# A feed-forward loop with its work reordered on TensorE, ScalarE and VectorE

### What does this kernel compute?

```python
x = x + _layernorm(attention(_layernorm(x)))
xf = _layernorm(x)                       # input of the feed-forward part, 1024 columns
logits = _gelu(xf @ router_w1 + router_b1) @ router_w2 + router_b2    # 8 experts, best 2 taken
v, integrated = zeros, xf
for _ in range(2):                       # two iterations
    ctx = concatenate([integrated, v])
    shared_ctrl = _gelu(ctx @ shared_w1 + shared_b1) @ shared_w2 + shared_b2    # 64 -> 3072
    ctrl = _experts(ctx, idx, expert_w1, ...)                         # 64 -> 3072 for each of the 2
    # a, b, g = split(ctrl); v_next = sigmoid(a)*v - softplus(b)*(x - mu); x_next = x + 0.1*sigmoid(g)*v_next
    # x_next, v_next: weighted sums of the shared and the two routed results
    halt = _sigmoid(_gelu(integrated @ halt_w1 + halt_b1) @ halt_w2 + halt_b2)
    integrated = integrated + halt * (x_next - integrated)
    v = v + halt * (v_next - v)
refined = _gelu(integrated @ refine_w1 + refine_b1) @ refine_w2 + refine_b2     # 1024 -> 2048 -> 1024
x = x + _layernorm(xf + integration_weight * refined)
```

### What does the change do?

Six things are moved, and no arithmetic is changed. `finish_sum` of the refinement's first block goes three full-width operations earlier in `second`. The flips of block 0 (`v0`, `i0`) go ahead of `part_e` on TensorE, and the copy of `v0` ahead of it on ScalarE. The two halting tiles of the next group's "A" go from behind `part_d` of block 0 to behind the flips of block 1, and its router logits behind them. The halting pass of the next group (`halt(g + 1, 0)`) goes between the tiles of "C". The pieces go behind other rounds (`spread_b`, `spread_d`). On ScalarE, `residual_in(g, 1)` goes from behind round 2 to behind round 5 of `part_b`.

```diff
...
                 route_gelu(a, 0)
+                halt_gelus(a, 0, "A")
                 gelus(a, 0, "A")
...
 
+    HALT_TILES, REST_TILES = (0, 1), (3, 4, 5, 6, 2)
     count_tiles(0, "R", (0, 1))
-    count_tiles(0, "A", ORDER)
+    count_tiles(0, "A", HALT_TILES)
+    count_tiles(0, "A", REST_TILES)
     for name, engine in (("lg", "v_x"), ("oh", "v_x"), ("m0", "a_x"), ("m1", "a_x"), ("m2", "a_x"), ("m3", "a_x"),
...
+
+    halts = [(0, 0)] + [h for g in range(NG) for h in ((g + 1, 0), (g, 1)) if h[0] < NG]
 
...
 
-    def first_layers(t, g, kind, rhs):
-        for i in ORDER:
+    def first_layers(t, g, kind, rhs, order):
+        for i in order:
             if i < 2:
...
 
-    def part_a(t, g):
-        first_layers(t, g, "A", [xfTv[:, kc, :] for kc in range(8)])
+    def part_a(t, g, order):
+        first_layers(t, g, "A", [xfTv[:, kc, :] for kc in range(8)], order)
 
...
 
+        spread_b = {1: (0, 1), 2: (1, 2), 3: (3, 3), 4: (6, 1), 5: (7, 1), 6: (8, 3), 7: (11, 1), 8: (12, 1), 9: (13, 3)}
+        spread_d = {2: (0, 2), 3: (2, 3), 4: (5, 3), 9: (8, 2), 12: (10, 3), 13: (13, 3)}
+
...
 
-                if g >= 2 and 1 <= 6 * b + k < 9:
-                    pieces_f(g - 2, 1, 2 * (6 * b + k - 1), 2)
+                if g >= 2 and 1 <= 6 * b + k < 10:
+                    pieces_f(g - 2, 1, *spread_b[6 * b + k])
 
...
                     halt(g, 1)
-                if g >= 1 and b == 0 and k >= 6:
-                    pieces_f(g - 1, 0, (0, 2, 5)[k - 6], (2, 3, 3)[k - 6])
-                if g >= 1 and b == 1 and k < 4:
-                    pieces_f(g - 1, 0, 8 + 2 * k, 2)
+                if g >= 1 and 9 * b + k in spread_d:
+                    pieces_f(g - 1, 0, *spread_d[9 * b + k])
                 if g + 1 < NG and b == 0 and k >= 5:
...
             part_b(g, 1)
-            if g >= 1:
-                part_e(g - 1)
             t.wait_ge(sem["v_k"], kop(g, 0, 0, "ib"))
...
             flip(g, "i0", IB[0])
+            if g >= 1:
+                part_e(g - 1)
             if g + 1 < NG:
                 route_tiles(t, g + 1)
-                route_logits(t, g + 1)
             t.wait_ge(sem["v_k"], kop(g, 0, 1, "ib"))
...
             flip(g, "v1", VB[1])
+            if g + 1 < NG:
+                part_a(t, g + 1, HALT_TILES)
+                route_logits(t, g + 1)
             for name in ("i1", "v1"):
                 t.wait_ge(sem[left(g, name)[0]], left(g, name)[1])
-            first_layers(t, g, "C", [intTv[:, kc, :] for kc in range(8)] + [vTv[:, kc, :] for kc in range(8)])
+            both = [intTv[:, kc, :] for kc in range(8)] + [vTv[:, kc, :] for kc in range(8)]
+            first_layers(t, g, "C", both, REST_TILES)
+            if g + 1 < NG:
+                halt(g + 1, 0)
+            first_layers(t, g, "C", both, HALT_TILES)
             part_d(g, 0)
             if g + 1 < NG:
-                part_a(t, g + 1)
+                part_a(t, g + 1, REST_TILES)
             part_d(g, 1)
-            if g + 1 < NG:
-                halt(g + 1, 0)
         pieces_f(NG - 2, 1, 0, 16)
...
+
+    def halt_gelus(a, g, kind):
+        if kind == "C" and g + 1 < NG:
+            a.wait_ge(sem["t_x"], pass_made[g + 1, "h0"])
         for c in range(2):
...
         def halt(g, it):
-            a.wait_ge(sem["v_hc"], 2 * g + it + 1)
+            a.wait_ge(sem["v_hc"], halts.index((g, it)) + 1)
             hl = (hl0, hl1)[it]
...
                     halt(g, 0)
-                if b == 1 and k == 2:
+                if b == 1 and k == 5:
                     residual_in(g, 1)
...
             load_table(AF.Gelu)
+            turned(g, "v0", vTv, 0)
             if g >= 1:
                 part_e(g - 1)
-            turned(g, "v0", vTv, 0)
             turned(g, "i0", intTv, 0)
...
             turned(g, "v1", vTv, 1)
+            if g + 1 < NG:
+                halt_gelus(a, g + 1, "A")
             gelus(a, g, "C")
+            halt_gelus(a, g, "C")
             load_table(AF.Softplus)
...
             if g > 0:
-                v.wait_ge(sem["a_h"], 2 * g + it)
+                v.wait_ge(sem["a_h"], 2 * g - 1 + it)
             v.tensor_copy((hl0, hl1)[it], xbank(g, name)[:, 0:2]).then_inc(sem["v_x"], 1)
...
             v.tensor_tensor(M, M, sa1, ALU.add).then_inc(sem["v_k"], 1)
+            if b == 1 and g >= 1:
+                finish_sum(2 * (g - 1), bank(4, 2))
             v.wait_ge(sem["a_c"], 2 * r + 18)
...
             v.tensor_tensor(M, M, T[5], ALU.add).then_inc(sem["v_k"], 1)
-            if b == 1 and g >= 1:
-                finish_sum(2 * (g - 1), bank(4, 2))
             done("A2")
...
             first(g, 1)
+            empty(g, "i1", intTv[:, :, 128:256])
             if g + 1 < NG:
                 route_in(g + 1)
-            empty(g, "i1", intTv[:, :, 128:256])
-            if g + 1 < NG:
                 route(g + 1)
+                halt(g + 1, 0)
             masked(g, 1)
...
             second(g, 1)
-            if g + 1 < NG:
-                halt(g + 1, 0)
         finish_sum(2 * (NG - 2) + 1, bank(4, 2))
...
         done = RING
-        e.wait_ge(sem["t_g"], tile_no[0, "A", 1] + 1)
+        e.wait_ge(sem["t_g"], tile_no[0, "A", 2] + 1)
         load_tokens(e, 1)
...
             if g + 2 < NG:
-                e.wait_ge(sem["t_g"], tile_no[g + 1, "A", 1] + 1)
+                e.wait_ge(sem["t_g"], tile_no[g + 1, "A", 2] + 1)
                 load_tokens(e, g + 2)
...
```

More of the change, by code:

```diff
@@ L890, in head_tensor @@
         route_tiles(t, 0)
-        part_a(t, 0)
+        part_a(t, 0, HALT_TILES)
+        part_a(t, 0, REST_TILES)
         t.wait_ge(sem["a_xt"], 13)
@@ L1022, in build_nc @@
         count_pass(g, "i0", "a_x")
+        count_pass(g, "i1", "v_x")
+        count_pass(g, "v1", "a_x")
         if g + 1 < NG:
             count_tiles(g + 1, "R", (0, 1))
+            count_tiles(g + 1, "A", HALT_TILES)
             count_pass(g + 1, "lg", "v_x")
-        count_pass(g, "i1", "v_x")
-        count_pass(g, "v1", "a_x")
+            count_pass(g + 1, "h0", "v_x")
         count_tiles(g, "C", ORDER)
@@ L1034, in build_nc @@
                 count_pass(g + 1, name, "a_x")
-            count_pass_tiles(g + 1, "A", ORDER)
-            count_pass(g + 1, "h0", "v_x")
+            count_pass_tiles(g + 1, "A", REST_TILES)
     count_pass(NG - 1, "j0", "a_x")
```

### What did one profiled run look like?

One profiled execution on the slowest core, in us unless ns is written; L12 is line 12 of the kernel. 1 busy time (PEld: TensorE's weight loads), 2 busy tenths in 40 slices (PEclk: granted clock), 3 DMA queues, 4 the chain that ended last, 5 costly groups with the idle time before them and its releaser, 6 DMA issues.

```text
span 2272.0 us, 50893 instructions; the slowest of 8 cores (2257.1 to 2272.0 us)
## 1 busy us (share of the span) xinstructions
PE 1982.2 (87%) x17328; PEld 1183.1 (52%) x17328; DVE 1176.0 (52%) x1771; ACT 1744.6 (77%) x2158; POOL 242.1 (11%) x404
## 2 busy tenths in 40 slices
PE   4779989999999999999888976888989898988974
PEld 3556656566565656655333443364646455554632
DVE  4643333333434333344111766868686868676770
ACT  3569989999999999999999355767575766667551
POOL 2011020110201102010112320000000000000011
PEclk9999999999999999999999988999999999999997
DMA  7432030210303102010357661125454646453566
GB/s 176 136 45 53 11 64 11 34 51 12 69 7 48 40 8 60 7 44 11 45 94 67 191 231 48 29 93 175 120 186 116 203 123 195 112 177 102 177 172 162
DMA packets 158065, 210.40 MB, mean 93 GB/s; under 512 B 79792, under 2 KB 81840, under 8 KB 157824
## 3 DMA queue, kind: packets, MB, share of 16 engines
q1 hardware_dynamic: 105040, 156.57, 22.8%
q0 software_dynamic: 52784, 50.59, 13.3%
HBM read 202.36 MB, written 29.49 MB: 102 GB/s over the span
## 4 chain that ended last, share of the span: by engine, by line
PE 51%; ACT 24%; issue 12%; DVE 7%; DMA 2%; DVEq 2%; ACTq 1%; SPq 1%; POOLq 0%; POOL 0%
ACT Ab L671 20%; PE pf L1068 11%; PE pf L564 9%; PE pf L556 5%; PE pf L519 4%; PE pf L1223 4%; PE pf L1153 4%; PE pf L1158 3%; PE pf L534 3%; PE pf L1156 1%; PE pf L1154 1%; DMA ring<-s_fw 1%; PE pf L1150 1%; ACT T L1338 1%; DVE bst L695 1%
## 5 line engine op out<-in xcount | busy, mean ns | idle before, releaser
L671 ACT ACTIVATE Ab<-pf,nshift 128x1024 bf16<-128x1024 f32 x1024 | 1060.3, 1124 | 50.9 <-PE pf L564 21.1
L564 PE MATMUL pf<-Ab,Vp 64*128 64x512 bf16 x4096 | 640.0, 377 | 5.1 <-DVE Ssum L754 0.6
L556 PE MATMUL pf<-Qp,Kp 64*128 64x512 bf16 x2048 | 403.8, 378 | 58.8 <-ACT Ab L671 53.4
L1338 ACT ACTIVATE T<-pf 128x512 f32<-128x512 f32 x480 | 262.5, 598 | 97.5 <-PE pf L1158 76.0
L564 PEld LDWEIGHTS pf<-Ab,Vp 64*128 64x128 bf16 x4096 | 240.4, 93 | 112.7 <-issue 97.3
L556 PEld LDWEIGHTS pf<-Qp,Kp 64*128 64x128 bf16 x2048 | 123.2, 93 | 268.4 <-issue 216.1
L519 PE MATMUL pf<-XnT,wkq 64*128 64x256 bf16 x3072 | 234.5, 271 | 17.4 <-ACT XnT L648 7.5
L519 PEld LDWEIGHTS pf<-XnT,wkq 64*128 64x128 bf16 x3072 | 167.0, 94 | 76.6 <-issue 30.1
L534 PE MATMUL pf<-wv,XnT 64*128 64x256 bf16 x2048 | 159.6, 280 | 2.4 <-PE pf L534 2.1
L1153 PE MATMUL pf<-CW,HL 128*128 128x512 bf16 x480 | 139.4, 401 | 19.3 <-ACT T L1338 18.2
L725 DVE TENSOR_SCALAR Kp<-pf,qkvb_pp 128x512 bf16<-128x512 f32 x64 | 48.0, 749 | 168.3 <-PE pf L519 168.2
(11 more groups left out here) (236 smaller groups left out, 2630.8 us busy)
## 6 DMA issues: line engine op xcount, KB each, us to landing
ring<-s_fw SPq DMA_DIRECT2D x368, 256.0 KB, 4.9
xt<-xb SPq DMA_DIRECT2D x32, 512.0 KB, 4.9
f2f<-fw POOLq DMA_DIRECT2D x32, 256.0 KB, 3.2
rb<-s_rc SPq DMA_DIRECT2D x64, 128.0 KB, 2.9
hx<-xb SPq DMA_DIRECT2D x16, 512.0 KB, 5.7
out<-hx SPq DMA_DIRECT2D x16, 512.0 KB, 4.1
XI<-out SPq DMA_DIRECT2D x16, 512.0 KB, 5.9
XB<-out POOLq DMA_DIRECT2D x16, 512.0 KB, 4.0
```

Of the source, the lines that this page charges most:

```text
L556: mm = t.matmul(bank(2 * (p % 2) + a), Kp[j % 2][64 * a:64 * a + 64, kt * 128:(kt + 1) * 128], Qp[j % 2][64 * a:64 * a + 64, qb * 512:(qb ...
L564: mm = t.matmul(bank(4 + a), Vpw[64 * r:64 * r + 64, j % 4, kt, 64 * a:64 * a + 128], Abuf[p % 4][64 * r:64 * r + 64, a * 512:(a + 1) * 51 ...
L671: a.activation(out=Abuf[p % 4], in_=bank(2 * (p % 2), 2), func=AF.Exp, scale=0.125, bias=nshift[:, p // 32:p // 32 + 1]).then_inc(sem["a_e ...
L1338: a.activation(out=TS[slot][:, hf * 512:(hf + 1) * 512], in_=bank(n % 4), func=func) \
```

### How fast was the old version?

| | before |
|---|---|
| time, median of 3 runs | 2272.18 us (2271.16 to 2272.53) |
| time of the profiled execution | 2273.68 us |
| span of its slowest core | 2272.0 us (cores 2257.1 to 2272.0) |
| TensorE matmul busy | 1982.2 us (87%) |
| ScalarE busy | 1744.6 us (77%) |
| VectorE busy | 1176.0 us (52%) |
| mean granted clock of TensorE, by core | 0.962 to 0.967 |

### What was expected?

The prediction took TensorE to bound the feed-forward part: 59 us of waits go, 12 us come back at the flips, the first and last group gain little, net about 45 us, so 2272 - 45 = 2227 us, 2210 to 2249 us 8 times in 10.

### Faster or slower?

Run time went down by 3.1%.

The kernel after takes 2206.26 us (median of 5 runs) against 2272.53 us before, a ratio of 0.9694 with a 95% interval of 0.9669 to 0.9719: 66 us faster. The profiled execution took 2203.69 us, with a span of 2202.1 us on its slowest core. In some executions the cores of one die ran at a lower clock; the ratios leave the worst of them out, and what follows goes by the profiled executions.

What follows compares the result with a forecast made beforehand.

Steps and rivals of the forecast that it cites:

- What bounds the loop: Feed-forward part: TensorE bounds the kernel, idle only at a few fixed places in each group of 107.3 us.
- The waits that go, 59 us: TensorE's waits for the refinement sum, turned copy, router's hidden layer and ScalarE's read-outs: together 59 us less.
- the wait for the sum: TensorE's wait for the refinement sum, 34.4 us in 7 waits: released about 3.5 us sooner each, 24 us.
- the turned copy and the router's layer: TensorE's waits of 11.0 and 9.1 us, to be covered by halting tiles and refinement: about 18 us gained.
- the read-outs: Rounds' waits for ScalarE's read-outs, 18.2 and 16.0 us: moved pieces and later residual fill half, 17 us.
- The new wait of the flips, 12 us: Block 0's flips, now ahead of the refinement, wait for VectorE's cast: 1.5 to 2 us a group, 12 us.
- The net of about 45 us: Whole kernel: waits removed less the flips' new wait, about 45 us off 2272 us, giving 2227 us.
- The danger that the prediction named: At block 0's cast: VectorE doesn't follow, flips wait away the gain, near 2280 us; slower by over 0.2%: chance 0.07.

### Why was the prediction wrong?

The prediction was 2227 us, within 2210 to 2249, and the kernel took 2206. Below, the loop stretch is a stretch of some seven groups inside the feed-forward part, between two like VectorE operations; it fell from 757.5 to 693.7 us, so it holds nearly the whole result. Step by step:

- **What bounds the loop (TensorE, with fixed waits in each group): right.** With the sum of the refinement moved alone, TensorE waited 22.2 us less in the loop stretch, and the stretch became 27.3 us shorter.
- **The waits that go, 59 us: right.** Over the feed-forward part the wait for the sum went from 34.4 to 14.2 us (20 against a forecast of 24), the turned copy and the router's layer from 20.1 to 1.4 us (19 against 18), the read-outs from 34.2 to 14.5 us (20 against 17): 59 us in all.
- **The new wait of the flips, 12 us: right in kind, too small.** The wait for block 0's cast grew from 9.8 to 30.7 us, so 21 us were given back. The prediction took the refinement's first layer to start at 1699.77 us, a microsecond after VectorE's cast of block 0 ended (1698.80), but the row it read holds only the last 117 of its 128 matmuls. The whole layer (row below) starts at 1698.57, 0.2 us ahead of the end of the cast. By this misreading alone some 1.2 us a group, 8 us in seven groups, were missing from the forecast of the wait. With the flips alone put back behind the refinement the loop stretch took 675.9 instead of 693.7 us; that part of the change costs 18 us.
- **The net of about 45 us: this step failed.** It added up idle time only. Inside the loop 38.6 us of waits went, fewer than forecast, and 25.2 us more came from the same matmuls running faster. The prediction priced every wait at its length, although the trace of before shows a granted clock of 0.50 behind the waits, which makes the work after a wait take up to twice as long. The two errors work against each other: with the new wait sized rightly, the forecast would have been further off.

```profile
1698.57 14.14 PE L1068 MATMUL pf<-intT,ring 128*128 128x256 bf16 x128
```

The main cause of the 66 us is therefore double: TensorE waits 38.6 us less in the loop, and with most of the waits gone it runs far less at half clock behind them, worth most of the 25.2 us. On core 0, the clock loss (TensorE's busy time, times what the granted clock lacks to 1.00) fell from 31.9 to 10.6 us in the loop stretch; that leaves some 3 us of the shorter work not explained. The second half is also shown by a kernel in which no work was moved: the kernel before with unused matmuls ahead of four waits in each group does 204 more matmuls in the loop stretch and still takes 729.7 instead of 757.5 us there; its own work takes 644.2 us, as in the kernel after (645.9), against 671.1 before.

Which of the moves brings the clock? Undone alone in the kernel after, the spread of the pieces costs 18.5 us, 11.4 of waits and 7.1 of work. The early sum costs 13.5 us undone, all of it waits on balance, because the half clock only changes its place, from behind the wait for the cast to behind the wait for the sum; moved alone in the kernel before it brought 27.3 us, 22.2 of waits and 5.1 of work. The moves overlap, since what the sum wins is partly handed back at the flips, and a clock loss removed at one wait partly comes back at others, so these numbers don't add up to the whole. Not undone alone were the halting tiles, the router logits and the halting pass at their new places, the later residual, and VectorE's copy of block 1's `i1`, which the diff also puts ahead of `route_in`; what each of them is worth stays open.

The danger that the prediction named, that VectorE would not follow and the wait of the flips would eat all, came true in part: VectorE's cast of block 0 sets the pace there, but it too came earlier, as the flips that wait for it are now some 97 us apart (1570.95 and 1668.00 us on core 0) where a group took 107.3 us.

### What carries over to other kernels?

Where TensorE bounds a loop, price a wait in it as its length plus what the granted clock shows behind it: here 38.6 us less of waits came with work that was 25.2 us shorter, most of it by the clock. To see whether a clock loss is worth anything, fill the waits with matmuls that compute nothing and watch the time of the rest; fill all of them, as the loss of one partly moves to the next. And put work that depends on nothing fresh (here the refinement) ahead of work that waits for another engine, not behind it. For a copy whose latency shows, independent tiles can be the cover: with block 0's flips back behind the refinement and 1.9 us of halting tiles left in front of the layers that read the copies, no wait for a copy came back. And read the start of a block of matmuls from its first one, not from where a window of the timeline begins.

### What was not expected of the hardware?

The same wait need not lower the clock on each core. In the kernel after, the 2.7 us wait for the cast is there on all cores, but on core 4 the refinement behind it ran at a granted clock of 1.00, where core 0 fell to 0.50:

```profile
1670.44 0.61 PE L1145 MATMUL pf<-identb,VB 128*128 128x128 bf16 x8 [2.70 <-DVE IB L1602]
...
1671.33 14.14 PE L1075 MATMUL pf<-intT,ring 128*128 128x256 bf16 x128
```

The same 128 matmuls took 15.80 us on core 0 after a wait of 2.69 us. Core 4's loop stretch was 687.5 us, those of the seven others 693.7 to 693.8, although core 4 waited no less (49.8 us against 47.8 for the median core). The wait for the sum that was left, 1.3 us in six of the seven groups, lowered the clock on neither.

In the kernel before, filling only the longest wait (4.6 us in each group) regained 7 us of work time; filling the short ones as well, 1.2 to 1.6 us, brought that to 27 us. Behind the long wait the clock loss did vanish, but part of it came back behind the short ones (on core 1, 12.9 us went and 5.7 came back). So the length of a wait is a poor guide to the clock lost behind it, and so is the loss that stands behind it in one trace.
